# A graph network on one core: gathered groups summed with their one-hots as weights, a transpose back, and relation one-hots compared in PSUM

## The chip, the cores and the metric

The kernel runs on 1 core of one Trainium2 chip. The metric is device time in microseconds (us) from the first to the last instruction of one launch, lower is better. Engines are named as in the profile: PE is TensorE's matmuls and PEld its weight loads, DVE is VectorE, ACT ScalarE, POOL GpSimd, SP SyncE. L1403 is line 1403 of the kernel before.

## What is computed

6250 nodes with 128 features, 206250 edges sorted by destination, each edge with one of 5 relation types, each node with one of 3 types. Two stages of a graph network stand one after the other, each with a residual and a layer norm:

```python
# stage 0: two SAGE convolutions (mean over incoming edges)
x = layernorm(x + sage(relu(sage(x))))            # agg = segment_sum(x[src], dst) / degree
# stage 1: three relational convolutions
def rgcn_conv(x, src, dst, etype, W, root, bias):
    seg = dst * R + etype                          # R = 5
    agg = segment_sum(x[src], seg, n * R) / max(count, 1)
    return einsum('nrd,rdk->nk', agg.reshape(n, R, -1), W) + x @ root + bias
h = concat([x, node_emb[node_type]])               # 256 wide
h = relu(rgcn_conv(h, W1)); h = relu(rgcn_conv(h, W2)); h = relu(rgcn_conv(h, W3))
x = layernorm(x + h)
```

## The kernel before, in words

**Stages.** A preparation packs the edges; the SAGE stage builds dense 0/1 adjacency matrices and multiplies with them (to about 1480 us). The three relational convolutions follow (`conv_*`, called v = 0, 1, 2 here): v = 0 from about 1490 to 4090 us, v = 1 to about 5570 us, v = 2 to the end. Features are kept as three bf16 pieces whose sum is the fp32 value (`PIECES = 3`, `ROW` = 384 columns; in v = 0 a row has 3 more columns that name the node type).

**Gathered groups.** A group is 4 tiles of 128 edges. POOL gathers the source rows of each tile with one indirect DMA (L1403) into `messages`, a ring of `MESSAGES` = 6 groups; for group i it waits until `group_psum` says that group i-6 has been multiplied. DVE makes `group_hot` (L1670), a one-hot of 120 columns (24 destination nodes times 5 relations) per edge, 4 groups ahead. PE's `group(v, g)` multiplies, per tile and per piece, with the 128x128 piece as weights and the 120 one-hot columns as moving data: 12 matmuls (L1416) that add up in one of two banks (`SUM_BANKS_G` = 0 and 1), and in v = 0 four more with 3 columns of weights (L1420) for the node types. DVE's `add(v, g)` adds the bank into `sums` (L1692, in v = 0 also `type_sums`, L1691). PE's group i waits for the add of group i-2 (`sums_added`), since there are two banks. v = 0 has 403 groups, v = 1 and v = 2 have 235 each.

**Ticks.** Every engine runs its own loop over half ticks; two half ticks, a tick, belong to one group. On PE: in the even half `group`; in v = 0 one `build` in each half, in v = 1 and 2 the dense steps (about 11 in each half), then a step of `finish` where one is due. On DVE: in the even half `onehots(i + 4)` and `add`; in v = 0 in the odd half `dense_onehots`; then steps of `finish`. Nothing orders the engines but the semaphores.

**Dense part.** In v = 0 the kernel builds the dense relation matrices that v = 1 and 2 use for 21 of the 49 node tiles. A pair of nodes takes one `lo_dense_hot` (L1679, 128 columns) and one `rel_hot` (L1680, 490 columns: `iota_rel`, a row of f16 numbers in SBUF, compared with one number for each partition). `dense_onehots` makes a batch of 4 pairs in each tick from tick 2 on, 336 batches. PE's `build(j)` takes two pairs, a couple, with 2 matmuls (L1432) into `couple_banks[j % 2]`, which has two PSUM banks; there are two such sets, so `build(j)` waits for the eviction of couple j-2. ACT evicts a couple with one instruction (L1562). In v = 1 and v = 2 PE multiplies the stored matrices with 5145 matmuls of 384 columns in each convolution (L1454).

**Windows.** After every 256 nodes (a window; 25 in v = 0, 14 each in v = 1 and 2) DVE's `scale` multiplies the sums with the inverse counts (L1731, in v = 1 L1728) and clears them (L1738). In v = 0 SP then copies small rows (L1310), PE multiplies with the weights (L1499 to L1503, L1507, L1478), ACT and DVE make table rows. These steps are spread over the 12 half ticks after the window's begin (9 in v = 1 and 2).

**Banks.** 0 and 1: groups; 2 to 5: the two sets for couples, of which v = 1 and 2 use 2 and 3 for the dense sums, 4 as `WIDE_BANK`, 5 as `ROOT_BANK`; 6 and 7: tables.

Of the kernel before, what the change touches and what calls it, by code (L numbers as in the profile page):

```python
# [33 lines left out]
PIECES = 3  # L34
# [11 lines left out]
BATCH = 4  # L46
# [49 lines left out]
class Plan:  # L96
# [80 lines left out]
def resnorm_gnn(nc, a, out):  # L177
# [27 lines left out]
    with ctx:  # L205
        sem = lambda name: ctx.enter_context(nc.semaphore(name))
        low_banks = [ctx.enter_context(nc.psum_tensor(f"bank{n}", [P, 512], f32)) for n in range(2)]
        couple_banks = [ctx.enter_context(nc.psum_tensor(f"couple_bank{n}", [P, 2, 512], f32)) for n in range(2)]
        high_banks = [ctx.enter_context(nc.psum_tensor(f"bank{n}", [P, 512], f32)) for n in range(6, 8)]
        bank = low_banks + [pair[:, n, :] for pair in couple_banks for n in range(2)] + high_banks  # L210
# [12 lines left out]
        def lay(offset, *tensors):  # L223
# [88 lines left out]
        (lo_dense_hot, rel_hot, iota_rel, stage), stage_end = lay(  # L312
            types_end, ("lo_dense_hot", [P, 2, BATCH, P], bf16), ("rel_hot", [P, 2, BATCH, REL_COLS], bf16), ("iota_rel", [P, REL_COLS], f16),
# [885 lines left out]
        group_hot_made, group_psum, sums_added = sem("group_hot_made"), sem("group_psum"), sem("sums_added")  # L1199
        inverse_in, types_window_in = [sem(f"inverse_in{n}") for n in range(2)], [sem(f"types_window_in{n}") for n in range(2)]  # L1200
# [18 lines left out]
        SUM_BANKS_G, DENSE_BANKS, WIDE_BANK, ROOT_BANK, TABLE_BANKS = (0, 1), (2, 3), 4, 5, (6, 7)  # L1219
# [8 lines left out]
        couple_at = lambda half: half - 2 * (REL_TICK + 1)  # L1228
        emb_all, typed_all = emb_1[EMB_AT:EMB_AT + EMB_ROWS, 0:WIDE], type_scaled[EMB_AT:EMB_AT + EMB_ROWS, 0, :]
# [176 lines left out]
        def conv_tensor(pe):  # L1406
            def group(v, g):
                i = GROUPS_BEFORE[v] + g
                to = bank[SUM_BANKS_G[i % 2]]
                if i >= 2:  # L1410
                    pe.wait_ge(sums_added, i - 1)
                pe.wait_ge(group_hot_made, i + 1)
                pe.wait_ge(gathered[i % MESSAGES], 16 * GROUP * (i // MESSAGES + 1))
                for t in range(GROUP):
                    for piece in range(PIECES):
                        mm = pe.matmul(to[:, 0:GROUP_COLS], messages[:, i % MESSAGES, t, piece * P:(piece + 1) * P], group_hot[:, i % MESSAGES, t, :],  # L1416
                                       start=(t == 0 and piece == 0), stop=(t == GROUP - 1 and piece == PIECES - 1))
# [766 lines left out]
```

## Time and profile before

| | |
|---|---|
| median of 3 runs | 7054.39 us (7010.49 to 7070.67) |
| the profiled execution: time / span | 7036.35 us / 7034.5 us |
| busy share of the span | PE 69%, PEld 43%, DVE 35%, ACT 18%, POOL 53% |
| mean granted clock of PE | 0.838 of full |
| chain that ended last, by engine | PE 39%, another core or an unknown queue 15%, issue 10%, DVE 9%, ACT 2% |

The profile is of one execution. The busy times of POOL are those of its indirect DMA instructions, that is of writing the descriptors. "idle before, releaser" tells what ended an engine's idle time; "remote" or "another core or an unknown queue" means that the profile has no work item for what released it, "issue" that it shows no wait at all. Starts of matmuls are recorded, their ends are modelled.

### The profile page before, as it was taken

How to read it: one execution, taken by the hardware profiler on the slowest of the kernel's cores; microseconds unless marked ns; L12 is line 12 of the kernel's file. 1: busy time of each engine (PE TensorE's matmuls, PEld its weight loads, DVE VectorE, ACT ScalarE, POOL GpSimd, SP SyncE). 2: the span in 40 equal slices, each digit the busy share in tenths (PEclk: the TensorE clock that was granted, in tenths of full speed). 3: DMA queues.
4: the chain of work that ended last, by engine and by line, in shares of the span. 5: the costliest groups of instructions: out<-in, count | busy, mean ns of one | idle time of the engine just before them, and what ended most of it. 6: DMA issues, size and time to landing. Idle time of an engine off the chain costs nothing.

```text
span 7034.5 us, 91554 instructions
## 1 busy us (share of the span) xinstructions
PE 4854.0 (69%) x34588; PEld 2994.7 (43%) x34588; DVE 2473.5 (35%) x7467; ACT 1275.2 (18%) x2385; POOL 3718.2 (53%) x3576
## 2 busy tenths in 40 slices
PE   2777789955555555555554447878788788888887
PEld 1544556633333333333323334444444455554544
DVE  5766661124444444444442211111112211111112
ACT  2544440013333333333330000000000000000000
POOL 4000000047676677776676646666666566666665
PEclk6888889977777777777766669999999899999999
DMA  2222216544334434434343334554545444444443
GB/s 77 96 114 96 90 65 232 218 130 114 113 112 118 118 107 120 122 111 122 106 121 90 92 115 140 170 161 148 168 140 170 154 138 141 143 140 146 139 139 104
DMA packets 428454, 903.90 MB, mean 128 GB/s; under 512 B 71171, under 2 KB 335117, under 8 KB 406125
## 3 DMA queue, kind: packets, MB, share of 16 engines
q0 software_dynamic: 169216, 348.44, 18.5%
q1 hardware_dynamic: 129028, 454.04, 17.9%
q10 hardware_dynamic: 129768, 95.53, 4.3%
q8 instruction: 278, 4.55, 0.3%
q14 instruction: 164, 1.34, 0.1%
HBM read 692.22 MB, written 205.05 MB: 128 GB/s over the span
## 4 chain that ended last, share of the span: by engine, by line
PE 39%; another core or an unknown queue 15%; issue 10%; DVE 9%; ACT 2%; SPq 1%; DMA 1%; DVEq 1%; POOL 0%; ACTq 0%; POOLq 0%
PE couple_bank L1454 23%; PE bank L1416 6%; PE couple_bank L1432 3%; DVE rel_hot L1680 2%; PE bank L1478 2%; PE bank L1420 2%; PE bank L1501 1%; DVE lo_dense_hot L1679 1%; ACT stage L1562 1%; DVE scaled L1731 1%; SPq L1310 1%; DVE sums L1692 1%; DVE type_scaled L1731 1%; DMA type_scaled<-node_hot 1%
## 5 line engine op out<-in xcount | busy, mean ns | idle before, releaser
L1403 POOL DMA_INDIRECT messages<-table,src_rows x2552 | 2722.8, 1067 | 1323.0 <-issue 707.2
L1454 PE MATMUL couple_bank<-slices,pieces 128*128 128x384 fp8e4 x10290 | 1970.9, 336 | 339.3 <-issue 328.8
L1454 PEld LDWEIGHTS couple_bank<-slices,pieces 128*128 128x128 bf16 x10290 | 989.6, 100 | 1171.6 <-issue 662.7
L1403 POOL DMA_INDIRECT messages<-table,rel_rows x940 | 911.1, 969 | 547.9 <-issue 251.2
L1692 DVE TENSOR_TENSOR sums<-sums,bank 128x120 f32 x873 | 236.3, 271 | 2292.9 <-remote 1856.2
L1416 PE MATMUL bank<-group_hot,messages 128*128 128x120 bf16 x10476 | 822.0, 235 | 284.9 <-issue 165.9
L1432 PE MATMUL couple_bank<-rel_hot,lo_dense_hot 128*128 128x490 bf16 x1344 | 456.6, 461 | 717.9 <-DVE rel_hot L1680 432.0
L1416 PEld LDWEIGHTS bank<-group_hot,messages 128*128 128x128 bf16 x10476 | 730.9, 109 | 490.7 <-issue 331.1
L1562 ACT CAST stage<-couple_bank 128x980 fp8e4<-128x980 f32 x672 | 640.8, 978 | 1472.7 <-remote 705.8
L1384 POOL IOTA iota_rel_i<- 128x250 int32 (+1 forms) x2 | 1.5, 776 | 1354.9 <-DMA table<-typed_rows 1354.9
L1691 DVE TENSOR_TENSOR type_sums<-type_sums,bank 3x120 f32 x403 | 107.5, 267 | 1459.2 <-remote 761.7
L1432 PEld LDWEIGHTS couple_bank<-rel_hot,lo_dense_hot 128*128 128x128 bf16 x1344 | 108.7, 107 | 920.4 <-DVE rel_hot L1680 557.7
L880 PE MATMUL couple_bank<-adjacency,x_pieces 128*128 128x384 bf16 (+1 forms) x2499 | 486.4, 337 | 0.0
L1680 DVE TENSOR_SCALAR rel_hot<-iota_rel,rel_dense 128x490 bf16<-128x490 f16 x1344 | 456.5, 340 | 0.0
L880 PE MATMUL couple_bank<-adjacency,h_pieces 128*128 128x384 bf16 (+1 forms) x2499 | 398.9, 320 | 0.0
L1670 DVE TENSOR_TENSOR group_hot<-iota,group_code 128x480 bf16<-128x480 f16 x873 | 345.8, 397 | 1.6
L1679 DVE TENSOR_SCALAR lo_dense_hot<-iota,lo_dense 128x128 bf16<-128x128 f16 x1344 | 340.8, 254 | 0.1
L1501 PE MATMUL bank<-scaled,w 128*128 128x256 f32 (+1 forms) x500 | 216.4, 616 | 129.6 <-DVE type_scaled L1731 129.6
L880 PEld LDWEIGHTS couple_bank<-adjacency,h_pieces 128*128 128x128 bf16 x2499 | 238.4, 98 | 151.8 <-issue 3.8
L856 PE MATMUL bank<-q_hot,lo_hot 128*128 128x100 bf16 x1568 | 116.3, 223 | 246.7 <-DVE rd_hot L1060 203.1
L880 PEld LDWEIGHTS couple_bank<-adjacency,x_pieces 128*128 128x128 bf16 x2499 | 229.6, 102 | 128.9 <-issue 31.6
L1057 DVE TENSOR_TENSOR lo_hot<-iota,lo_code 128x1024 bf16<-128x1024 f16 x392 | 266.4, 680 | 45.2 <-PE bank L858 26.5
(269 smaller groups left out, 3650.4 us busy)
## 6 DMA issues: line engine op xcount, KB each, us to landing
slices<-relations_d SPq DMA_DIRECT2D x70, 1200.0 KB
slices<-relations_d SPq DMA_DIRECT2D x70, 1152.0 KB
adjacency_d<-adjacency SPq DMA_DIRECT2D x15, 4704.0 KB, 14.5
adjacency<-adjacency_d SPq DMA_DIRECT2D x15, 4704.0 KB, 15.0
relations_d<-stage ACTq DMA_DIRECT2D x84, 500.0 KB
messages<-table,src_rows POOLq DMA_INDIRECT x2552
relations_d<-stage ACTq DMA_DIRECT2D x84, 480.0 KB
inverse<-inverse_d SPq DMA_DIRECT2D x52, 640.0 KB
```

Source lines behind the costliest of these rows:

```text
L880: mm = pe.matmul(bank[SUM_BANKS[k % 2]][:, 0:cols], pieces[:, h, piece, :], adjacency[HALF[c]][:, h, 0:cols], start=(m == 0), stop=(m == N ...
L1057: vec.tensor_tensor(hot[:, i % 2, :, 0:cols].rearrange("p u (c t) -> p u c t", t=2), iota[:, 0:cols].rearrange("p (c t) -> p c t", t=2).un ...
L1403: pool.indirect_dma_start(messages[:, i % MESSAGES, t, 0:ROWS[v]], None, GATHERED[v], bass.IndirectOffsetOnAxis(ap=rows[:, e:e + 1], axis= ...
L1416: mm = pe.matmul(to[:, 0:GROUP_COLS], messages[:, i % MESSAGES, t, piece * P:(piece + 1) * P], group_hot[:, i % MESSAGES, t, :], start=(t ...
L1432: mm = pe.matmul(couple_banks[j % 2][:, q, 0:REL_COLS], lo_dense_hot[:, b % 2, m + q, :], rel_hot[:, b % 2, m + q, :], start=True, stop=True)
L1454: mm = pe.matmul(bank[DENSE_BANKS[K % 2]][:, 0:CHUNK], pieces[M % PIECE_RING][:, tile % PIECE_TILES, piece * P:(piece + 1) * P], slice_of_ ...
L1501: pe.matmul(to[half], w1[:, r, f_cols[half]], scaled[:, r, 0:cols], start=(r == 0), stop=False)
L1562: act.copy(to, from_banks, saturate=False).then_inc(rel_evicted, 1)
L1670: vec.tensor_tensor(group_hot[:, i % MESSAGES, :, :].rearrange("p k (c t) -> p k c t", t=2), iota16[:, 0:GROUP_COLS].rearrange("p (c t) -> ...
L1679: vec.tensor_scalar(lo_dense_hot[:, b % 2, m, :], iota16[:, :], lo_dense[:, b * BATCH + m:b * BATCH + m + 1], None, ALU.is_equal)
L1680: op = vec.tensor_scalar(rel_hot[:, b % 2, m, :], iota_rel[:, :], rel_dense[:, b * BATCH + m:b * BATCH + m + 1], None, ALU.is_equal)
L1692: vec.tensor_tensor(sums[:, ds(base, GROUP_COLS)], sums[:, ds(base, GROUP_COLS)], from_bank[:, 0:GROUP_COLS], ALU.add).then_inc(sums_added, 1)
```

## The change

- In `group` the operands change places: the 120 one-hot columns become the weights, and the whole row of a message (384 columns, in v = 0 387) the moving data. 4 matmuls instead of 12 (16 in v = 0). The result has one row for each of the 120 segments, and the three pieces side by side.
- A new DVE step `fold(v, g)` in the even half adds the three pieces into `folded` (one reduction of 120x384 to 120x128; in v = 0 also a copy of 3 columns). It frees the bank.
- A new PE step `turn(v, g)` in the odd half transposes `folded` into a new `TURN_BANK` = 4 (one fp32 transpose, two in v = 0).
- `add` moves from the even half to the odd half, and reads `TURN_BANK`. `turn` of group i waits for `fold` of i and for `add` of i-1.
- There is one set of two banks for couples instead of two: `build(j)` waits for the eviction of couple j-1.
- `iota_rel` becomes fp32 numbers in PSUM (bank 5) instead of f16 in SBUF.
- `windows_before` and `scale` count with `2 * g + 1`, as the add is half a tick later, and a window's matmuls in v = 2 wait for one more semaphore (`normed`), since bank 4 is now shared.

```diff
-        couple_banks = [ctx.enter_context(nc.psum_tensor(f"couple_bank{n}", [P, 2, 512], f32)) for n in range(2)]
+        couple_bank = ctx.enter_context(nc.psum_tensor("couple_bank", [P, 2, 512], f32))
...
+        iota_rel = bank[5][:, 0:REL_COLS]
...
                 if i >= 2:
-                    pe.wait_ge(sums_added, i - 1)
+                    pe.wait_ge(pieces_folded, i - 1)
...
+                width = ROW + (NODE_TYPES if v == 0 else 0)
                 for t in range(GROUP):
-                    for piece in range(PIECES):
-                        mm = pe.matmul(to[:, 0:GROUP_COLS], messages[:, i % MESSAGES, t, piece * P:(piece + 1) * P], group_hot[:, i % MESSAGES, t, :],
+                    mm = pe.matmul(to[0:GROUP_COLS, 0:width], group_hot[:, i % MESSAGES, t, :], messages[:, i % MESSAGES, t, 0:width], start=(t == 0), stop=(t == GROUP - 1))
+                mm.then_inc(group_psum, 1)
+
+            def turn(v, g):
+                i = GROUPS_BEFORE[v] + g
+                pe.wait_ge(pieces_folded, i + 1)
+                if i:
+                    pe.wait_ge(sums_added, i)
+                mm = pe.transpose(bank[TURN_BANK][:, 0:GROUP_COLS], folded[0:GROUP_COLS, i % 2, 0:FEAT], ident[0:GROUP_COLS, 0:GROUP_COLS])
                 if v == 0:
...
+                    mm = pe.transpose(bank[TURN_BANK][0:NODE_TYPES, TYPE_COLS:TYPE_COLS + GROUP_COLS], folded[0:GROUP_COLS, i % 2, FEAT:FEAT + NODE_TYPES], ident[0:GROUP_COLS, 0:GROUP_COLS])
+                mm.then_inc(group_turned, 1)
...
-                if j >= 2:
-                    pe.wait_ge(rel_evicted, j - 1)
+                if j:
+                    pe.wait_ge(rel_evicted, j)
...
-                    op = vec.tensor_scalar(rel_hot[:, b % 2, m, :], iota_rel[:, :], rel_dense[:, b * BATCH + m:b * BATCH + m + 1], None, ALU.is_equal)
+                    op = vec.tensor_scalar(rel_hot[:, b % 2, m, :], iota_rel, rel_dense[:, b * BATCH + m:b * BATCH + m + 1], None, ALU.is_equal)
...
+            def fold(v, g):
+                i = GROUPS_BEFORE[v] + g
+                vec.wait_ge(group_psum, i + 1)
+                if i >= 2:
+                    vec.wait_ge(group_turned, i - 1)
+                from_bank = bank[SUM_BANKS_G[i % 2]]
+                if v == 0:
+                    vec.tensor_copy(folded[0:GROUP_COLS, i % 2, FEAT:FEAT + NODE_TYPES], from_bank[0:GROUP_COLS, ROW:ROW + NODE_TYPES])
+                vec.tensor_reduce(folded[0:GROUP_COLS, i % 2, 0:FEAT], from_bank[0:GROUP_COLS, 0:ROW].rearrange("p (k f) -> p f k", f=FEAT), AX.X, ALU.add).then_inc(pieces_folded, 1)
...
-                vec.wait_ge(group_psum, i + 1)
+                vec.wait_ge(group_turned, i + 1)
...
-                from_bank = bank[SUM_BANKS_G[i % 2]]
+                from_bank = bank[TURN_BANK]
...
                             onehots(i + LEAD)
+                        fold(v, half // 2)
+                    if half % 2 == 1 and half < plan.half_ticks:
                         add(v, half // 2)
```

## Rows read from the trace of the kernel before

**Rows 1.** Four stretches: busy time of each engine (instructions), PE's granted clock, DMA
```profile
core 0: us, PE busy (x) PEld busy (x) DVE busy (x) ACT busy (x) POOL busy (x), PEclk, DMA share, GB/s
1490.00:3700.00 2210.00, 1202.59 (x7630) 721.36 (x7630) 1038.62 (x3930) 700.32 (x836) 1547.11 (x1366) 0.73 0.40 116
3770.00:4080.00 310.00, 131.71 (x950) 96.19 (x948) 71.53 (x191) 12.80 (x27) 203.01 (x201) 0.63 0.32 89
4160.00:5545.00 1385.00, 1117.61 (x7871) 656.73 (x7872) 249.85 (x627) 30.89 (x73) 906.34 (x935) 0.95 0.50 158
5590.00:6990.00 1400.00, 1156.07 (x8023) 695.66 (x8024) 251.12 (x719) 5.62 (x19) 918.82 (x933) 0.93 0.46 142
```

**Rows 2.** Waits of POOL, 1490 to 3700 us: us in total, times, longest
```profile
POOL messages L1403 <- issue: 388.5, 1273, 0.4
POOL messages L1403 <- PE bank L1420: 175.6, 53, 11.4
POOL messages L1403 <- remote: 98.8, 40, 4.3
```

**Rows 3.** The chain, 4160 to 5545 us: its shares by line
```profile
by line: PE couple_bank L1454 64.0%; issue 17.9%; PE bank L1416 11.7%; another core or an unknown queue 2.5%; PE bank L1522 0.8%; PE couple_bank L1521 0.6%; DVE h_wide L1785 0.5%; DVE scaled L1728 0.5%; DMA messages<-table,rel_rows 0.4%; DV
```

**Rows 4.** Timeline of DVE, v = 0: one whole tick (start, us)
```profile
2602.69 0.39 DVE L1670 TENSOR_TENSOR group_hot<-iota,group_code 128x480 bf16<-128x480 f16 x1
2603.01 0.26 DVE L1691 TENSOR_TENSOR type_sums<-type_sums,bank 3x120 f32 x1
2603.20 0.26 DVE L1692 TENSOR_TENSOR sums<-sums,bank 128x120 f32 x1
2603.39 0.23 DVE L1679 TENSOR_SCALAR lo_dense_hot<-iota,lo_dense 128x128 bf16<-128x128 f16 x1
2603.55 0.33 DVE L1680 TENSOR_SCALAR rel_hot<-iota_rel,rel_dense 128x490 bf16<-128x490 f16 x1
2603.81 0.23 DVE L1679 TENSOR_SCALAR lo_dense_hot<-iota,lo_dense 128x128 bf16<-128x128 f16 x1
...
2605.07 0.39 DVE L1670 TENSOR_TENSOR group_hot<-iota,group_code 128x480 bf16<-128x480 f16 x1
```

**Rows 5.** Timeline of POOL, v = 0: one DMA instruction beside a batch of one-hots, one without
```profile
2500.78 2.79 POOL L1403 DMA_INDIRECT messages<-table,src_rows  x1 [0.30 <-issue]
2503.87 0.95 POOL L1403 DMA_INDIRECT messages<-table,src_rows  x1 [0.30 <-issue]
```

**Rows 6.** Timeline, SAGE stage: three fp32 transposes, what follows them, and a DVE reader
```profile
1127.60 0.49 PE L887 MATMUL bank<-ident,x_T 128*128 128x128 f32 x3
1127.93 1.30 PE L880 MATMUL couple_bank<-adjacency,h_pieces 128*128 128x384 bf16 x7
1128.13 0.69 DVE L1124 BATCH_NORM_STATS2 stats<-bank 128x6 f32<-128x128 f32 x3 [2.70 <-PE bank L887]
```

**Rows 7.** Groups by line: line engine op xcount | busy us, mean ns | idle before
```profile
L1748 DVE TENSOR_TENSOR rest_w<-bank,table_rows 128x384 f32<-128x384 f32 x98 | 42.7, 473 | 24.8 <-ACT table_rows L1583 24.4
L1136 DVE TENSOR_SCALAR h_T<-bank,moments,rstd 128x128 f32<-128x128 f32 x49 | 17.2, 404 | 0.9 <-DVE rstd L1131 0.4
L1073 DVE TENSOR_REDUCE inv_deg<-count_row 128x48 f32<-128x240 f32 x131 | 52.2, 398 | 51.6 <-ACT count_row L975 51.0
L1785 DVE TENSOR_REDUCE h_wide<-scaled 128x256 f32<-128x1280 f32 x14 | 20.8, 1487 | 0.5
L1562 ACT CAST stage<-couple_bank 128x980 fp8e4<-128x980 f32 x672 | 640.8, 978 | 1472.7 <-remote 705.8 <-PE couple_bank L1432 647.2 <-issue 102.4
```

**Rows 8.** Timeline of DVE, v = 0: adds around one window
```profile
2609.18 0.28 DVE L1692 TENSOR_TENSOR sums<-sums,bank 128x120 f32 x1 [0.19 <-issue]
...
2611.06 2.49 DVE L1731 TENSOR_TENSOR scaled<-sums,inverse 128x1280 f32<-128x1280 f32 x1
...
2619.72 0.26 DVE L1692 TENSOR_TENSOR sums<-sums,bank 128x120 f32 x1
...
2633.48 0.26 DVE L1692 TENSOR_TENSOR sums<-sums,bank 128x120 f32 x1
...
2640.30 0.26 DVE L1692 TENSOR_TENSOR sums<-sums,bank 128x120 f32 x1
```

**Rows 9.** Timeline of PE, v = 1: groups and dense steps
```profile
4902.87 0.79 PE L1416 MATMUL bank<-group_hot,messages 128*128 128x120 bf16 x12
4903.50 3.74 PE L1454 MATMUL couple_bank<-slices,pieces 128*128 128x384 fp8e4 x22
4907.07 0.79 PE L1416 MATMUL bank<-group_hot,messages 128*128 128x120 bf16 x12
...
4915.32 0.79 PE L1416 MATMUL bank<-group_hot,messages 128*128 128x120 bf16 x12
```

**Rows 10.** Timeline of DVE, v = 1: the add of the group of 4915.32, and the next
```profile
4922.00 0.28 DVE L1692 TENSOR_TENSOR sums<-sums,bank 128x120 f32 x1 [8.76 <-remote]
...
4924.43 0.28 DVE L1692 TENSOR_TENSOR sums<-sums,bank 128x120 f32 x1 [1.82 <-remote]
```

**Rows 11.** Timeline of DVE, v = 1: a window
```profile
4893.32 1.43 DVE L1728 TENSOR_TENSOR scaled<-sums,inverse 128x1280 f32<-128x1280 f32 x1
...
4898.11 0.40 DVE L1670 TENSOR_TENSOR group_hot<-iota,group_code 128x480 bf16<-128x480 f16 x1
```

More of the change, by code:

```diff
@@ L153, in windows_before @@
     def windows_before(self, g):
-        return len([1 for at, (kind, _) in zip(self.begun, self.fins) if kind == "window" and at < 2 * g])
+        return len([1 for at, (kind, _) in zip(self.begun, self.fins) if kind == "window" and at < 2 * g + 1])
     def first_node(self, i):
@@ L207, in resnorm_gnn @@
         low_banks = [ctx.enter_context(nc.psum_tensor(f"bank{n}", [P, 512], f32)) for n in range(2)]
-        couple_banks = [ctx.enter_context(nc.psum_tensor(f"couple_bank{n}", [P, 2, 512], f32)) for n in range(2)]
-        high_banks = [ctx.enter_context(nc.psum_tensor(f"bank{n}", [P, 512], f32)) for n in range(6, 8)]
-        bank = low_banks + [pair[:, n, :] for pair in couple_banks for n in range(2)] + high_banks
+        couple_bank = ctx.enter_context(nc.psum_tensor("couple_bank", [P, 2, 512], f32))
+        bank = low_banks + [couple_bank[:, n, :] for n in range(2)] + [ctx.enter_context(nc.psum_tensor(f"bank{n}", [P, 512], f32)) for n in range(4, 8)]
         SIZE = {f32: 4, i32: 4, bf16: 2, f16: 2, f8: 1}
@@ L303, in resnorm_gnn @@
         (inverse, h_wide), _ = lay(FIN, ("inverse", [P, 2, WINDOW * RELATIONS], f32), ("h_wide", [P, 2, CHUNK], f32))
-        (sums, scaled, rest_w, messages, group_hot, root_part), all_end = lay(
+        (sums, scaled, rest_w, messages, group_hot, root_part, folded), all_end = lay(
             A0, ("sums", [P, RING_COLS], f32), ("scaled", [P, RELATIONS, WINDOW], f32), ("rest_w", [P, RELATIONS * FEAT], f32),
-            ("messages", [P, MESSAGES, GROUP, TYPED_ROW], bf16), ("group_hot", [P, MESSAGES, GROUP, GROUP_COLS], bf16), ("root_part", [P, NODES_PADDED], f32))
+            ("messages", [P, MESSAGES, GROUP, TYPED_ROW], bf16), ("group_hot", [P, MESSAGES, GROUP, GROUP_COLS], bf16), ("root_part", [P, NODES_PADDED], f32),
+            ("folded", [P, 2, FEAT + 4], f32))
         (type_sums, type_scaled, types_in, node_hot), types_end = lay(
@@ L1525, in finish @@
                         pe.wait_ge(scaled_made, WINDOWS_BEFORE[v] + w + 1)
+                        pe.wait_ge(normed, CHUNKS + i)
                         for r in range(RELATIONS):
@@ L1543, in conv_tensor @@
                         group(v, half // 2)
+                    if half % 2 == 1 and half < plan.half_ticks:
+                        turn(v, half // 2)
                     if v == 0:
@@ L1710, in scale @@
                 cols = window_cols(v, w)
-                after = max([g for g in range(PLANS[v].groups) if 2 * g <= PLANS[v].begun[PLANS[v].number["window", w]]])
+                after = max([g for g in range(PLANS[v].groups) if 2 * g + 1 <= PLANS[v].begun[PLANS[v].number["window", w]]])
                 vec.wait_ge(sums_added, GROUPS_BEFORE[v] + after + 1)
@@ L1850, in conv_vector @@
                             onehots(i + LEAD)
+                        fold(v, half // 2)
+                    if half % 2 == 1 and half < plan.half_ticks:
                         add(v, half // 2)
```

18 lines of the change are left out of this document (7 added, 11 removed).

## The prediction

> **What bounds the kernel now.** I read the page first, then the busy times of four stretches, then waits and the chain in them, and last timelines of single ticks. The reader is to see which loop a tick waits for. The relational convolutions take about 5500 of the 7034 us, and the change touches only them.
>
> v = 0 with its one-hot batches is the stretch 1490 to 3700 us [rows 1]. POOL has 1366 DMA instructions there, four for a group, so 341.5 groups in 2210 us: 6.47 us a tick. POOL's own part is 1547.11 / 1366 = 1.133 us busy and 388.5 / 1273 = 0.305 us of issue [rows 1, 2], four times 1.438 = 5.75 us. On top POOL stood still for 175.6 + 98.8 us because `group_psum` was not there [rows 2], 0.80 us a tick. DVE's own tick is much shorter: from one `group_hot` to the next, 2602.69 to 2605.07, it needs 2.38 us, of which the batch is 1.68 (four pairs at 0.42: 0.16 for the 128 columns, 0.26 for the 490), the add 0.38 and the one-hots 0.32 [rows 4]. To this comes what a window costs the loop of PE and DVE: three ticks of 10.54, 13.76 and 6.82 us, 31.1 in all, where three plain ones would be 7.1 [rows 8]. 24 us over some 16.5 groups are 1.45 us a tick. So that loop needs 3.83 us and POOL 5.75: POOL sets the pace, and the ring of 6 messages nearly carries the windows.
>
> v = 1 and v = 2 have 935 and 933 DMA instructions in 1385 and 1400 us, 5.93 and 6.00 us a tick [rows 1], though PE's recorded work repeats after 4.2 us (4902.87, 4907.07) [rows 9], and POOL's four instructions take 4 x (906.34 / 935 + 0.305) = 5.10 us. The difference is a thing that I can see but not explain: signals of PE arrive late. The group whose matmuls are recorded at 4915.32 is added by DVE only at 4922.00, after 8.76 us of waiting for something that the profile has no item for; the next comes 2.43 us later [rows 9, 10]. PE's load does not seem to be the reason, for at 3770 to 4080 us, where a tick has 16 short matmuls and nothing else, a tick is 310 / 50.25 = 6.17 us as well [rows 1]. So I expect nothing from fewer matmuls as such. The chain of v = 1 puts 64% on the dense matmuls and 17.9% on issue [rows 3], which is this same delay seen from PE.
>
> **Group matmuls.** Removed: 12 matmuls of 120 columns, 0.63 us together (4902.87 to 4903.50) [rows 9]. Added: 4 of 384 columns; 22 of that size fill 4907.07 - 4903.50 = 3.57 us, 0.162 each, 0.65 in all [rows 9]. That is no gain on PE at the full clock. In v = 0 the 4 matmuls of the node types go away; PE is not what its ticks wait for.
>
> **Turn.** Three fp32 transposes of 128 columns take 1127.93 - 1127.60 = 0.33 us, 0.11 each [rows 6]: 0.22 in v = 0, 0.11 else; in v = 0 the granted clock is 0.73 on average [rows 1], about half of the time at the low level, so 0.33. In v = 1 and 2 PE's tick grows by 0.65 + 0.11 - 0.63 = 0.13 us; over 470 ticks 61 us if PE sets them, nothing if POOL does. The chain is on PE for much of it, but part of that is delay, so I take half: +30 us.
>
> **Fold.** No row has this reduction. The reductions shown take 398 ns for 240 columns in and 1487 for 1280 [rows 7], 1.05 ns a column, so 384 columns give 0.55 us, 0.48 without the 0.07 that overlaps the next instruction [rows 4]. The copy of 3 columns goes by the 3x120 add, 0.19 [rows 4]. Fold: 0.67 us in v = 0, bounds 0.4 (the 240-column row) to 0.9.
>
> **rel_hot from PSUM.** Bounds: nothing changes (0.26 net) to the 128-column tensor_scalar from PSUM, 0.404, plus 362 columns at 473 / 384 ns [rows 7], 0.85, net 0.78. I take the PSUM row of 384 columns scaled up, 0.473 x 490 / 384 = 0.60, net 0.53, because its size is nearest. That adds 4 x (0.53 - 0.26) = 1.08 us to each tick with a batch.
>
> **What POOL gets back.** A DMA instruction beside a batch lasted 2.79 us and the next 0.95 [rows 5]. The mean is 1.133 with batches and 203.01 / 201 = 1.010 without [rows 1]. If the new comparison leaves POOL alone, its tick falls from 5.75 to 4 x (1.010 + 0.305) = 5.26 us at best. The Trainium skill (SBUF — State Buffer, Who interferes with whom) says why: a DVE instruction in a two-port mode and a GpSimd one shut each other out, and an operand in PSUM can't use such a mode. By that rule alone v = 0 would gain 4 x 0.123 = 0.49 us a tick; the row on the 2.79 us agrees with it.
>
> **The added waits.** The add used to need one crossing, PE to DVE, with two banks of slack. Now each tick has group, fold, turn, add in a row. DVE does nothing between fold and add, so the round trip lies open: 0.20 from the end of transposes to a DVE reader (1127.93 to 1128.13) [rows 6], about as much again or less on the way out, for which I take 0.06, and the turn itself: 0.06 + 0.33 + 0.20 = 0.59 us. DVE's tick becomes 2.38 + 1.08 + 0.67 + 0.59 = 4.72, with windows 6.17 us. That is more than POOL's 5.26 (or 5.75): in v = 0 DVE and PE become the bound. Behind the waiting turn on PE stand the next build, the next group and hence `group_psum`, for which POOL waits. On top come the late signals. They cost POOL 0.80 us a tick now; a loop that has no slack can't cost less than part of it. I take 0.60: 6.77 against 6.47, +0.30 x 341.5 = +102 us.
>
> **Couples.** Builds are half a tick apart, over 2 us, and an eviction takes 0.978 us [rows 7] plus two short signals, so one set of banks is enough: 0 us. If ticks sank to 2.4 us as in the bursts of [rows 4] it would bind; they no longer can.
>
> **Windows in v = 1 and 2.** DVE is away from 4893.32 to 4898.11, 4.8 us [rows 11], then one-hots and fold, 0.8, after an add of 0.3: turn comes some 6.1 us after the last one where PE needs 4.3. 1.8 us for 14 windows is 25 us, in v = 2 about 20. Part of it hides under delays that are there anyway: half, +23 us.
>
> **Sum.** 102 + 30 + 23 = +155 us on the profiled 7036 us: 7191. The median of the runs shown is 7054, 18 above the profiled one, so 7209, say 7210 us.
>
> **Rivals.** (a) *The lock on POOL is what counts.* If the comparison from PSUM is cheap and the round trip stays hidden, the DVE loop is about 2.38 + 0.67 + 0.3 + 1.45 = 4.8 us, POOL stays the bound at 5.26 + 0.80 = 6.06, -0.41 x 341.5 = -140 us: 6914; if the delays shrink too, down to 6780. The SBUF page's rule speaks for it, and so does the row of 2.79 us; DVE's sum speaks against it. (b) *Signals late twice.* In v = 1 POOL halts about once for two groups: twice 5.93 us [rows 1] less eight instructions of 0.96 + 0.30 us leaves a halt of 1.8 us. If turn's second crossing lets only one through, each tick has the whole halt of some 1.8 us instead of half: +0.89 x 470 = +418, and the same over 60 ticks of v = 0, +54: with the +155 about 7680. It decides once the second signal comes more than a group's 5 us after the first. For it: the 8.76 us wait [rows 10]. (c) *Nothing moves:* DVE's new loop ends level with POOL's present one and the late signals go on as they do: 6984 to 7125.
>
> **Chances.** Forecast (above 7125) 0.40, (b) 0.12, (c) 0.20, (a) 0.28. A run of this kernel can tell about 1% from no change; faster by over 1% 0.28, within 0.20, slower 0.52. The forecast's own range is 7125 to 7330. The range to hold 8 in 10 takes in (a) down to 6830 and the dear ends of both prices (rel_hot 0.78, fold 0.9: 1.2 us more a tick, +400) up to 7500; outside are the bottom of (a) and most of (b).
>
> **What would show it.** rel_hot at about 600 ns and the reduction at about 550; POOL's instructions near 1.01 us in v = 0, with more idle time before them; ticks of 6.8 us in v = 0; DVE's wait before the add short and regular; v = 1 and v = 2 at 5.9 to 6.1 us a tick. Wrong if the late signals vanish with the longer matmuls, or if rel_hot keeps 330 ns.

## The result and the profile after

| | before | after |
|---|---|---|
| median of 10 runs | 7049.55 us | 7239.09 us |
| lowest and highest | 7010.49 to 7070.83 | 7228.7 to 7257.8 |
| the profiled execution: time / span | 7036.35 / 7034.5 us | 7227.51 / 7225.7 us |
| busy share PE, DVE, ACT, POOL | 69%, 35%, 18%, 53% | 72%, 48%, 18%, 50% |

The changed kernel takes 1.0273 times as long as the one before, 95% interval 1.0252 to 1.0294: 190 us more, where 155 were forecast. The first and last gathers of each convolution in the two traces say where: v = 0 grew from 2598.8 to 2773.8 us, v = 1 from 1391.3 to 1396.7, v = 2 from 1409.5 to 1410.4. Nearly the whole loss, 175 of 191 us by the two spans, is v = 0's; the stretches between the convolutions take 9 us more together.

The busy times of four stretches after, which answer to [rows 1] (columns as there; the first stretch is the part of v = 0 with batches, the second its end, then v = 1 and v = 2):
```profile
core 0: us, PE busy (x) PEld busy (x) DVE busy (x) ACT busy (x) POOL busy (x), PEclk, DMA share, GB/s
1490.00:3860.00 2370.00, 1489.40 (x4236) 657.89 (x4236) 1702.29 (x4560) 715.87 (x831) 1391.87 (x1355) 0.60 0.37 107
3960.00:4250.00 290.00, 137.47 (x432) 82.35 (x432) 98.09 (x279) 12.80 (x27) 193.76 (x193) 0.61 0.33 92
4330.00:5715.00 1385.00, 1114.20 (x6195) 677.92 (x6196) 367.92 (x845) 30.01 (x72) 911.44 (x932) 0.92 0.51 158
5780.00:7180.00 1400.00, 1156.94 (x6403) 712.25 (x6404) 374.97 (x948) 5.62 (x19) 923.04 (x933) 0.93 0.46 142
```
With four DMA instructions to a group the first row is 2370 / (1355 / 4) = 7.00 us a tick, where [rows 1, 2] gave 6.47. POOL's instruction fell from 1.133 to 1391.87 / 1355 = 1.027 us, and yet POOL is slower: it now stands still for 1.79 us a tick instead of 0.80, as its waits in that stretch say (us in total, times, longest), beside those of [rows 2]:
```profile
POOL messages L1405 <- PE bank L1418: 468.0, 103, 16.7
POOL messages L1405 <- issue: 372.6, 1182, 1.0
POOL messages L1405 <- remote: 137.9, 70, 6.1
```
The chain of the same stretch shows who it waits for. DVE's comparison heads it:
```profile
by line: DVE rel_hot L1691 23.4%; issue 14.6%; PE couple_bank L1440 7.5%; DVE lo_dense_hot L1690 6.3%; another core or an unknown queue 5.9%; PE bank L1509 3.5%; PE bank L1418 3.5%; SPq L1312 2.6%; DVE sums L1713 2.6%; PE bank L1486 2.5%; P
```
The groups by line that answer to the prices of the prediction (busy us, mean ns | idle before). The comparison, the reduction, its copy, the eviction and the two transposes:
```profile
L1691 DVE TENSOR_SCALAR rel_hot<-bank,rel_dense 128x490 bf16<-128x490 f32 x1344 | 953.3, 709 | 0.0
L1702 DVE TENSOR_REDUCE folded<-bank 120x128 f32<-120x384 f32 x873 | 478.4, 548 | 1332.0 <-remote 766.9
L1701 DVE COPY folded<-bank 120x3 f32<-120x3 f32 x403 | 59.3, 147 | 211.4 <-remote 110.7 <-PE bank L1418 67.6 <-issue 32.4
L1573 ACT CAST stage<-couple_bank 128x980 fp8e4<-128x980 f32 x672 | 655.5, 975 | 1630.0 <-PE couple_bank L1440 1086.3 <-issue 356.0 <-remote 187.3
L1427 PE MATMUL bank<-ident,folded 120*128 120x120 f32 x873 | 313.3, 359 | 708.2 <-DVE folded L1702 496.5 <-issue 210.8
L1429 PE MATMUL bank<-ident,folded 120*3 120x120 f32 x403 | 151.6, 376 | 0.0
```
One plain tick of v = 0, which answers to [rows 4]: the timeline of DVE, then that of PE for the same time.
```profile
2643.70 0.27 DVE L1712 TENSOR_TENSOR type_sums<-type_sums,bank 3x120 f32 x1 [0.86 <-PE bank L1429]
2643.90 0.26 DVE L1713 TENSOR_TENSOR sums<-sums,bank 128x120 f32 x1
...
2646.64 0.71 DVE L1691 TENSOR_SCALAR rel_hot<-bank,rel_dense 128x490 bf16<-128x490 f32 x1
2647.28 0.39 DVE L1681 TENSOR_TENSOR group_hot<-iota,group_code 128x480 bf16<-128x480 f16 x1
2647.60 0.14 DVE L1701 COPY folded<-bank 120x3 f32<-120x3 f32 x1
2647.67 0.53 DVE L1702 TENSOR_REDUCE folded<-bank 120x128 f32<-120x384 f32 x1
2649.27 0.27 DVE L1712 TENSOR_TENSOR type_sums<-type_sums,bank 3x120 f32 x1 [1.07 <-PE bank L1429]
```
```profile
2648.26 0.46 PE L1427 MATMUL bank<-ident,folded 120*128 120x120 f32 x1
2648.51 0.41 PE L1429 MATMUL bank<-ident,folded 120*3 120x120 f32 x1
```
The tick takes 2649.27 - 2643.70 = 5.57 us. DVE is busy or waits for its own round trip from end to end: adds 0.39, batch 3.19, one-hots 0.32, fold 0.60 (2647.60 to 2648.20), then 1.07 us until the transposes are there, of which 0.06 pass before PE starts, 0.66 in the two transposes, 0.35 on the way back. The last of these is longer than usual: the tick before waited 0.86 us (first line of the fence), so did 214 of the 333 ticks with a batch (0.85 to 0.90), and the median way back is 0.14. With 0.86 the tick is 5.36 us. There is nothing left to shorten in a burst: a tenth of the ticks with a batch take 5.36 us or less (starts of the sums add) and half of them 5.43 or less, where before it was 2.38 and 5.26. And four POOL instructions with their issue are 4 x (1.027 + 372.6 / 1182) = 5.37 us. The two loops are level, so there is next to no slack to catch up in what a window costs. What it costs is in the two adds around it, 25.0 us apart (DVE), with the matmuls that `turn` stands behind (PE):
```profile
2577.45 0.26 DVE L1713 TENSOR_TENSOR sums<-sums,bank 128x120 f32 x1
...
2602.28 0.27 DVE L1712 TENSOR_TENSOR type_sums<-type_sums,bank 3x120 f32 x1 [12.05 <-PE bank L1429]
2602.47 0.26 DVE L1713 TENSOR_TENSOR sums<-sums,bank 128x120 f32 x1
```
```profile
2594.66 1.22 PE L1507 MATMUL bank<-type_scaled,emb 18*128 18x256 f32 x2 [3.39 <-DMA type_scaled<-node_hot]
2595.81 4.63 PE L1509 MATMUL bank<-scaled,w 128*128 128x256 f32 x10
...
2601.71 0.33 PE L1427 MATMUL bank<-ident,folded 120*128 120x120 f32 x1
```

### The profile page after: what moved, and what is told of

The parts are those of the page before. It is cut to its first block, busy times and chain, and to the rows that moved or that the text cites. A ratio compares the mean times of both kernels' runs of the same rounds, so it can differ in the third digit from the quotient of the medians.

```text
span 7225.7 us, 79931 instructions
## 1 busy us (share of the span) xinstructions
PE 5179.9 (72%) x27268; PEld 2968.8 (41%) x27268; DVE 3453.0 (48%) x8743; ACT 1296.0 (18%) x2385; POOL 3588.3 (50%) x3576
## 4 chain that ended last, share of the span: by engine, by line
PE 31%; DVE 20%; another core or an unknown queue 14%; issue 9%; DVEq 1%; SPq 1%; ACT 1%; DMA 1%; POOL 0%; ACTq 0%; POOLq 0%
PE couple_bank L1462 15%; DVE rel_hot L1691 8%; PE bank L1418 5%; PE bank L1427 3%; PE couple_bank L1440 2%; DVE folded L1702 2%; DVE lo_dense_hot L1690 2%; DVE group_hot L1681 2%; PE bank L1509 1%; DVE sums L1713 1%; PE bank L1486 1%; DVE scaled L1752 1%; SPq L1312 1%; DVEq L1706 1%
## 5 line engine op out<-in xcount | busy, mean ns | idle before, releaser
L1405 POOL DMA_INDIRECT messages<-table,src_rows x2552 | 2584.0, 1013 | 1643.6 <-issue 694.7
L1702 DVE TENSOR_REDUCE folded<-bank 120x128 f32<-120x384 f32 x873 | 478.4, 548 | 1332.0 <-remote 766.9
L1440 PE MATMUL couple_bank<-rel_hot,lo_dense_hot 128*128 128x490 bf16 x1344 | 613.6, 555 | 629.7 <-DVE rel_hot L1691 302.5
L1418 PE MATMUL bank<-messages,group_hot 128*120 128x384 bf16 (+1 forms) x3492 | 962.7, 412 | 52.5 <-DMA messages<-table,src_rows 36.0
L1691 DVE TENSOR_SCALAR rel_hot<-bank,rel_dense 128x490 bf16<-128x490 f32 x1344 | 953.3, 709 | 0.0
L1427 PE MATMUL bank<-ident,folded 120*128 120x120 f32 x873 | 313.3, 359 | 708.2 <-DVE folded L1702 496.5
L1418 PEld LDWEIGHTS bank<-messages,group_hot 128*120 128x120 bf16 x3492 | 598.6, 172 | 348.0 <-issue 182.6
L880 PE MATMUL bank<-adjacency,x_pieces 128*128 128x384 bf16 (+1 forms) x2499 | 485.8, 337 | 0.0
L880 PE MATMUL bank<-adjacency,h_pieces 128*128 128x384 bf16 (+1 forms) x2499 | 398.9, 320 | 0.0
L880 PEld LDWEIGHTS bank<-adjacency,h_pieces 128*128 128x128 bf16 x2499 | 238.4, 98 | 151.8 <-issue 3.8
```

Source lines behind the costliest of these rows:

```text
L880: mm = pe.matmul(bank[SUM_BANKS[k % 2]][:, 0:cols], pieces[:, h, piece, :], adjacency[HALF[c]][:, h, 0:cols], start=(m == 0), stop=(m == N ...
L1405: pool.indirect_dma_start(messages[:, i % MESSAGES, t, 0:ROWS[v]], None, GATHERED[v], bass.IndirectOffsetOnAxis(ap=rows[:, e:e + 1], axis= ...
L1418: mm = pe.matmul(to[0:GROUP_COLS, 0:width], group_hot[:, i % MESSAGES, t, :], messages[:, i % MESSAGES, t, 0:width], start=(t == 0), stop= ...
L1427: mm = pe.transpose(bank[TURN_BANK][:, 0:GROUP_COLS], folded[0:GROUP_COLS, i % 2, 0:FEAT], ident[0:GROUP_COLS, 0:GROUP_COLS])
L1440: mm = pe.matmul(couple_bank[:, q, 0:REL_COLS], lo_dense_hot[:, b % 2, m + q, :], rel_hot[:, b % 2, m + q, :], start=True, stop=True)
L1691: op = vec.tensor_scalar(rel_hot[:, b % 2, m, :], iota_rel, rel_dense[:, b * BATCH + m:b * BATCH + m + 1], None, ALU.is_equal)
```

## Experiments

The kernel before took 7050 us in the runs of the result, and 7033, 6947, 7043 and 6941 us in four further groups of runs (e1 to e4; e5 to e8; e9 to e11; e12). So each ratio is to the kernel before of its own group. e12, whose v = 0 is that of the kernel before, has ticks 1.7% shorter there (6.36 us against 6.47). Theory 1 is that of the prediction. "Halt" is POOL's waits for `group_psum` (those named PE and remote) in 1490 to 3700 us (in the changed kernel to 3860), a tick. e9 and e10 stand in their own section.

| run | edit | median | ratio to before (95%) | DVE's shortest tenth of ticks | tick in v = 0 | POOL instruction | halt |
|---|---|---|---|---|---|---|---|
| before | | 7050 | | 2.38 | 6.47 | 1.133 | 0.80 |
| e11 | before, iota_rel fp32 in SBUF | 7018 | 0.9973 (0.9952 to 0.9993) | 2.97 | 6.48 | 1.125 | 0.85 |
| e3 | before, one set | 7091 | 1.0082 (1.0059 to 1.0106) | 3.63 | 6.66 | 1.108 | 1.12 |
| e1 | after, iota_rel f16 in SBUF | 7107 | 1.0102 (1.0043 to 1.0161) | 3.85 | 6.53 | 1.095 | 1.01 |
| e2 | before, one set, iota_rel in PSUM | 7099 | 1.0077 (1.0056 to 1.0098) | 3.89 | 6.69 | 1.023 | 1.54 |
| e4 | after, add behind the batch | 7092 | 1.0068 (1.0044 to 1.0091) | 4.42 | 6.59 | 1.037 | 1.33 |
| after | | 7239 | 1.0273 (1.0252 to 1.0294) | 5.36 | 7.00 | 1.027 | 1.79 |
| e12 | before, half rows in v = 1, 2 | 6956 | 1.0018 (0.9996 to 1.0039) | 2.38 | 6.36 | 1.121 | 0.74 |
| e8 | e5, add behind the batch | 6987 | 1.0066 (1.0038 to 1.0094) | 2.92 | 6.36 | 1.086 | 0.88 |
| e5 | fold and turn alone | 7017 | 1.0104 (1.0067 to 1.0140) | 3.61 | 6.37 | 1.095 | 0.84 |
| e6 | e4, banks handed over singly | 7150 | 1.0298 (1.0267 to 1.0330) | 4.42 | 6.82 | 1.045 | 1.48 |
| e7 | after, group matmuls twice in v = 1, 2 | 7202 | 1.0370 (1.0345 to 1.0395) | 5.35 | 7.00 | 1.024 | |

The rows from e12 on belong to the two faster groups.

### e1: the comparison undone

```diff
-        iota_rel = bank[5][:, 0:REL_COLS]
+        (lo_dense_hot, rel_hot, iota_rel, stage), stage_end = lay(..., ("iota_rel", [P, REL_COLS], f16), ...
```


> The changed kernel with one part undone: iota_rel is again a row of f16 numbers in SBUF. Theory 1 (DVE's own work and the open round trip set the ticks of v = 0): a rel_hot step falls from 0.64 to 0.26 us net, a tick of DVE by 1.5 us, from 5.4 to 3.9 us, below POOL's 5.75; v = 0 goes back to about the pace of before, so 7239 - 165 = about 7075 us (7040 to 7110). Theory 2 (fold, turn and the second crossing cost what was lost, the comparison not): the time stays at 7200 to 7240 us.

7107 us, 132 below the changed kernel (120 by the ratios), and 3 us inside the top of what theory 1 expected. Theory 1 holds: with the cheap comparison v = 0 goes from 7.00 to 6.53 us a tick. The traced execution took 7071 us, the shortest of four that went up to 7133, so a typical tick is somewhat longer. The row of its stretch 1490 to 3700 us shows DVE's busy share down from 72% to 56% and PE's clock back at 0.72:
```profile
1490.00:3700.00 2210.00, 1279.84 (x4244) 601.51 (x4244) 1227.90 (x4571) 716.65 (x833) 1481.38 (x1353) 0.72 0.40 115
```

### e2 and e3: the comparison and the one set, each without fold and turn

```diff
 # e3, e2
-                if j >= 2:
-                    pe.wait_ge(rel_evicted, j - 1)
+                if j:
+                    pe.wait_ge(rel_evicted, j)
 # e2 alone
+        iota_rel = bank[5][:, 0:REL_COLS]
```


> The kernel before with two parts of the change alone: iota_rel as fp32 in bank 5 and, to have that bank free, one set of two banks for couples. Theory 1: DVE's tick grows from 2.4 to 3.9 us, with windows 5.3 us, and stays below POOL, whose DMA instructions fall from 1.13 to about 1.01 us: v = 0 gets faster by up to 0.49 us a tick, the time is 6890 to 7000 us. Theory 2b (every microsecond of DVE in v = 0 counts, since the late signals leave no slack): +1.5 us x 336 ticks, slower, 7200 us or more.

> The kernel before with one part of the change alone: one set of two banks for couples. Theory 1: builds are over 2 us apart and an eviction takes 0.98 us, so nothing: 7050 us within 35. Rival (the second set lets PE run ahead when signals come late): 7080 to 7150 us.

e3 is a miss: the one set costs 58 us by itself, where I expected nothing. e2 costs the same, 66 us, so the comparison from PSUM adds 8 us by the medians and nothing by the ratios: rival 2b with its 7200 us falls, and so does the gain that theory 1 left open. POOL did get what the forecast's rival (a) promised, 1.108 to 1.023 us an instruction, 0.34 us a tick, but its halts grew by 0.42:
```profile
POOL messages L1403 <- issue: 349.5, 1143, 0.4
POOL messages L1403 <- PE bank L1420: 304.3, 59, 13.3
POOL messages L1403 <- remote: 205.6, 119, 3.8
```
Why the one set costs is in PE's waits for the eviction, 1490 to 3700 us, first of the kernel before, then of e3:
```profile
PE couple_bank L1432 <- ACT stage L1562: 144.5, 51, 11.2
```
```profile
PE couple_bank L1431 <- ACT stage L1561: 512.4, 250, 16.9
```
An eviction is 0.975 us, so a wait of 16.9 us is no eviction. The timelines of PE, POOL, ACT and DVE of e3 show one of 10.66 us:
```profile
2602.85 1.00 PE L1431 MATMUL couple_bank<-rel_hot,lo_dense_hot 128*128 128x490 bf16 x2
2614.51 1.00 PE L1431 MATMUL couple_bank<-rel_hot,lo_dense_hot 128*128 128x490 bf16 x2 [10.66 <-ACT stage L1561]
```
```profile
2609.70 0.96 POOL L1402 DMA_INDIRECT messages<-table,src_rows  x1 [0.30 <-issue]
2613.67 0.96 POOL L1402 DMA_INDIRECT messages<-table,src_rows  x1 [3.02 <-remote]
```
```profile
2613.48 0.97 ACT L1561 CAST stage<-couple_bank 128x980 fp8e4<-128x980 f32 x1 [11.24 <-remote]
```
```profile
2613.54 0.27 DVE L1690 TENSOR_TENSOR type_sums<-type_sums,bank 3x120 f32 x1 [13.07 <-remote]
```
PE's matmuls for the couple end at 2603.85. Yet ACT begins to evict them at 2613.48, DVE adds the group at 2613.54 and POOL goes on at 2613.67: three engines are released within 0.2 us, 2.8 us after POOL fell silent (2610.66). These look like the late signals of [rows 10]. They hit every engine that waits for PE, not DVE and POOL alone, and with one set PE itself soon waits for the echo of its own signal. What holds them back no run settles. That POOL was issuing is not enough. In the same trace ACT starts on the couple before 0.04 us after its matmuls' end (2601.23), in the middle of an instruction of POOL:
```profile
2600.23 1.00 PE L1431 MATMUL couple_bank<-rel_hot,lo_dense_hot 128*128 128x490 bf16 x2 [3.65 <-issue]
2600.88 0.96 POOL L1402 DMA_INDIRECT messages<-table,src_rows  x1 [0.30 <-issue]
2601.27 0.97 ACT L1561 CAST stage<-couple_bank 128x980 fp8e4<-128x980 f32 x1 [1.09 <-issue]
```

### e4: the round trip hidden

```diff
-                    if half % 2 == 1 and half < plan.half_ticks:
-                        add(v, half // 2)
                     if v == 0 and half % 2 == 1 and 0 <= half // 2 - REL_TICK < REL_BATCHES:
...
                         dense_onehots(half // 2 - REL_TICK)
+                    if half % 2 == 1 and half < plan.half_ticks:
+                        add(v, half // 2)
```


> The changed kernel with DVE's add moved behind the batch of one-hots in the same half tick, so that the way fold, turn, add no longer lies open. Theory 1: about 1.0 us of DVE's wait goes in each of 336 ticks; POOL's 6.06 us a tick are the floor, so v = 0 falls from 7.1 to 6.1 to 6.4 us a tick and the time is 6900 to 7010 us. Rival (the ticks are set by windows and late signals, the wait only comes back elsewhere): 7200 to 7240 us.

7092 us, 148 below the changed kernel (144 by the ratios), but 80 above the top of what I expected. The round trip does lie behind the batch now: DVE's shortest ticks fall from 5.36 to 4.42 us, by 0.94 of the 1.0 expected. The mean tick falls by 0.41 only, as the halts shrink from 1.79 to 1.33 us and not to 0.80.

### e5 and e8: fold and turn alone

Both other parts are undone, and `turn` writes back into the group's own bank, whose sums `fold` has just read; e8 moves the add as e4 does.
```diff
-                mm = pe.transpose(bank[TURN_BANK][:, 0:GROUP_COLS], folded[...], ident[...])
+                mm = pe.transpose(bank[SUM_BANKS_G[i % 2]][:, 0:GROUP_COLS], folded[...], ident[...])
```


> The changed kernel with the other two parts undone: iota_rel in SBUF and two sets of banks for couples; the transposes go back into the bank that the fold has just read, so that no further bank is needed. What is left of the change is group, fold, turn and the late add. Theory 1b (the parts cost by themselves: one set 58 us, fold and turn the 16 us by which e1_iota_sbuf lies above e3_before_one_set): 7033 + 16 = about 7050 us (7020 to 7080). Rival (fold and turn cost the 74 us that e1_iota_sbuf showed, whatever the sets): 7090 to 7120 us.

> e5_fold_turn_alone with DVE's add moved behind the batch, as in e4_add_after_batch. Theory 1b: DVE's tick is some 3.9 us there with the open wait and 2.9 without, both below POOL's 5.75, so little: 7020 to 7060 us, 0 to 30 us below e5_fold_turn_alone. Rival (ticks after a window run at the loop's own pace and every microsecond there counts, as the one set's cost suggests): 40 us or more below e5_fold_turn_alone.

e5 is 1.04% above before, 72 us (47 to 97 by the interval), e8 46 us. The rival of e5 comes nearer than my 16 us, and e5's ratio is that of e1, which has one set. Beside fold and turn the one set costs nothing that can be measured, though the two intervals leave room for some 50 us either way. In v = 0 fold and turn are nearly free: e5 has 6.37 us and e8 6.36 us a tick where e12, with the v = 0 of the kernel before and in a group as fast, has 6.36 us. The stages by first and last gather put the rest of e5's 62 us over e12 (spans 7014.9 and 6952.4) at 12 in v = 0, 16 between the convolutions, 23 and 11 in v = 1 and 2, where e12 gathers half the bytes; e8 has 3, 9, 10 and 0. e1 and the changed kernel show only 5 in v = 1 against the kernel before. Single profiled executions don't place these 10 to 30 us firmly, and where this part of the loss lies stays open. e8 is 29 us below e5 by the medians, inside theory 1b's 0 to 30; but their v = 1, where the code is the same, differs by 14 us too.

### e6: two banks handed over one by one

```diff
-            act.copy(to, from_banks, saturate=False).then_inc(rel_evicted, 1)
+            for q in range(2):
+                act.wait_ge(rel_psum, 2 * j + q + 1)
+                from_bank = couple_bank[:, q, 0:REL_COLS].rearrange("p (c d) -> p c d", d=2)
+                act.copy(stage[:, u % 2, :, 4 * m + 2 * q:4 * m + 2 * q + 2], from_bank, saturate=False).then_inc(rel_evicted, 1)
```


> e4_add_after_batch, and each of the two banks of the one set is handed over by itself: ACT evicts them with two instructions instead of one, PE's second matmul waits for the second alone. Theory 1b: the cost of the one set goes, 7091 - 58 = about 7033 us (7000 to 7060), and lower, down to 6950 us, if POOL's shorter instructions (1.04 instead of 1.13 us) then count. Rival (the one set costs nothing where the tick is over 4.4 us anyway): 7080 to 7100 us.

A miss: 7150 us, against 7092 for e4 in a slower group. The edit changed a price that I took for proportional. Evicting half the columns is dearer than evicting all of them, by line:
```profile
L1572 ACT CAST stage<-couple_bank 128x490 fp8e4<-128x490 f32 x1344 | 1465.0, 1257 | 771.1 <-PE couple_bank L1440 496.4 <-remote 211.1 <-issue 61.8
```
That is 2 x 1.26 = 2.5 us a couple against 0.975, 5.0 us a tick: ACT became a third loop at the pace of the others. In the timelines an eviction undisturbed is 1.08 us (four in 4.31). So e6 says nothing on whether the one set still costs at ticks of 4.4 us; e1 beside e5, whose shortest ticks are 3.6 to 3.9 us, finds no cost, within some 50 us.

### e7: more work for PE in v = 1 and v = 2

```diff
-                for t in range(GROUP):
+                for t in list(range(GROUP)) * (2 if v else 1):
```


> The changed kernel with the four group matmuls of every tick of v = 1 and v = 2 done twice (the second pass starts the sum anew, so nothing is left out). It adds 4 x 0.162 = 0.65 us to each of 470 ticks of PE. Theory 3 (POOL with its late signals sets the ticks there, PE has slack): 7239 to 7300 us, ticks of 5.95 to 6.1 us. Rival (PE sets them, as the share of the chain says): 7239 + 0.65 x 470 = about 7545 us. My forecast's half would be about 7390 us.

7202 us, below the changed kernel's own 7239, though in a faster group. The two convolutions take 1372.7 and 1394.3 us, no more than in e5, e6 and e8 of the same group (1386.6 to 1400.2 and 1398.5 to 1409.4). PE's 0.65 us a tick cost nothing: the rival with its +305 us falls, and with it my half. The stretch 4345 to 5725 us shows what happened to PE's busy time:
```profile
4345.00:5725.00 1380.00, 1199.13 (x7249) 779.15 (x7250) 376.71 (x864) 32.32 (x76) 911.56 (x934) 0.99 0.50 159
```
The granted clock is 0.99 where the changed kernel has 0.92 there, so 153 us of added matmuls (235 x 0.65) lengthen PE's busy time by only some 85 us. The ratio to before, 1.0370, is above the changed kernel's 1.0273 because the kernel before is faster in this group and v = 0 of the changed kernel is not: its ticks are 7.00 us in both.

### e9, e10 and e12: what POOL's halts are not

```diff
-MESSAGES = 6
+MESSAGES = 5          # e9; 7 in e10
-    ROWS = [TYPED_ROW, ROW, ROW]
+    ROWS = [TYPED_ROW, ROW // 2, ROW // 2]          # e12, with the tables seen as twice as many rows
```


> The kernel before with a ring of 5 messages instead of 6. Theory 4 (the ring is what carries POOL over windows and late signals, so what delays PE and DVE costs as soon as the ring is run down): POOL stands still longer everywhere, 0.3 to 0.8 us a tick more than its 0.8 to 1.0, the time is +250 to +600 us. Rival (POOL's halts are a fixed price of each signal, whatever the depth): within 40 us of before.

> The kernel before with a ring of 7 messages; to make room, lo_dense_hot and iota_rel lie where the SAGE weights and preparation numbers were, and one block less of table rows is held in v = 1. Theory 4: POOL's halts fall, 0.1 to 0.5 us a tick, v = 0 most of all: 6800 to 6970 us if before is 7033. Rival: within 40 us of before.

> The kernel before with half of the bytes in each gathered row of v = 1 and v = 2: the indirect DMAs are as many, with 128 rows each, but a row is 192 columns (384 bytes) instead of 384 columns, so the sums there are not the reference's; everything else is issued as before. It asks what POOL's halts of 0.97 to 1.00 us a tick there are, which neither the ring's depth (5, 6, 7) nor 0.65 us more of PE moved. Theory 5 (they are the landing of the gathered bytes: what comes after POOL waits for data on the way): ticks fall from 5.93 and 6.01 us towards POOL's own 5.1, by 0.4 to 0.85 us, and the time by 190 to 400 us. Rival (they are a price of the signals or of the instructions, not of the bytes): ticks of 5.8 to 6.1 us, the time within 60 us of before.

7028, 7040 and 6956 us, 0.9978 (0.9957 to 1.0000), 1.0001 (0.9982 to 1.0019) and 1.0018 of their own kernels before: neither the depth of the ring nor half of the gathered bytes moves the time. Theories 4 and 5 fall. In v = 1 POOL's waits of the kernel before (4160 to 5545 us), of e9 (4180 to 5565) and of e10 (4185 to 5565) are the same row three times:
```profile
POOL messages L1403 <- remote: 222.5, 111, 4.1
```
```profile
POOL messages L1403 <- remote: 217.7, 109, 4.0
```
```profile
POOL messages L1409 <- remote: 216.9, 107, 5.1
```
One halt of 2.0 us for about two groups, whatever the ring. Together with e3's release of three engines soon after POOL fell silent, this would fit signals of PE that are held back while POOL issues, so that a deeper ring only lets POOL issue longer before it must stop for them. It is a guess that no run tests, and it can't be the whole rule, as the eviction at 2601.27 in e3 shows.

### e11: type or place

```diff
-            types_end, (...), ("iota_rel", [P, REL_COLS], f16),
+        (iota_rel,), iota_end = lay(SAGE_W, ("iota_rel", [P, REL_COLS], f32))
```


> The kernel before with iota_rel as fp32 in SBUF instead of f16; two sets of banks for couples stay. It tells the operand's type from its place in PSUM, and doses DVE without the one set. If the type alone makes the price, rel_hot takes about 0.71 us as in the changed kernel and POOL's instructions fall to 1.02 to 1.04 us; if PSUM makes it, rel_hot stays near 0.34 us and POOL at 1.13 us. For the time, theory 1: POOL keeps the pace, within 60 us of before, or faster where POOL's instructions get shorter; rival (each microsecond of DVE counts): +1.5 us x 336 = +500 us at the dear price.

Both halves count. By line:
```profile
L1684 DVE TENSOR_SCALAR rel_hot<-iota_rel,rel_dense 128x490 bf16<-128x490 f32 x1344 | 642.2, 478 | 0.0
```
From one instruction to the next the comparison takes 0.26 us for f16 in SBUF [rows 4], 0.38 for fp32 in SBUF and 0.64 for fp32 in PSUM. POOL's instruction stays at 1.125 us with fp32 in SBUF and falls to 1.023 only with PSUM (e2): it is the place that sets POOL free. 0.5 us more of DVE in each tick cost nothing, 7018 us. That is the one kernel of the study that is a shade faster than before (0.0007 to 0.0048 of it), too little to build on.

## Why the prediction was right

**What was right.** The loop of DVE and PE came to set the pace of v = 0: e1 and e4 each take one piece out of that loop and each gets back 120 to 150 of the 190 us. The reduction (548 ns against 550), POOL's instruction (1.027 against 1.010), the start of `turn` (0.06 us) and the direction of every part of v = 0 came out.

**rel_hot.** 0.64 us net where I took 0.53; the row of 384 columns scaled up was too low, the dear bound was 0.78. Four of them are 0.43 us a tick more than I had. The Trainium skill (VectorE: DVE Perf Modes, Why PSUM operands drop a tier) says that an operand in PSUM keeps fp32 at one element a cycle, and its tier table gives fp32 in SBUF two; 0.64 against 0.38 us agrees in direction, less than twofold.

**Turn and the way back.** 0.86 us in most ticks where I took 0.59, 0.27 a tick more (the tick drawn above has 1.07). The two transposes took 0.66 and not 0.33, the return 0.14 and not 0.20. 259 of 333 pairs ran at the lower level of the granted clock, half of full, where the median pair takes 0.66; the 74 at full clock take 0.43. At the 0.73 that I priced with, the pair would have been about 0.55 (an estimate, the mean of the two), so the larger part of the miss is mine: the 0.11 of [rows 6] is the spacing of transposes, and the last one's end comes later than the next start. The rest is the clock, 0.60 in the stretch. Why it was granted less the rows don't say: PE was busy for 54% of its stretch before and for 63% after.

**Fold.** 0.60 against 0.67. So DVE's bare tick was 5.36 us where the sum had 4.72, 0.64 too low (+0.43 + 0.27 - 0.07, and rounding).

**Windows and late signals.** I put 1.45 + 0.60 = 2.05 us on top; 7.00 less 5.36 is 1.64. Here the sum was too high, by 0.41 us, and by luck this error made up for two thirds of the one before: 6.77 forecast, 7.00 measured. (A window's 24 us I spread over 16.5 groups; 403 groups and 25 windows make it 16.1, 1.49 us a tick and not 1.45.) Of the change in v = 0 I had 102 us, and it was 175.

**v = 1 and v = 2.** I gave them 30 + 23 us; the stages grew by 5.4 and 0.9. The step that failed is "I take half" of PE's growth: e7 shows that five times as much PE work is free there. The stages' growth leaves at most some 6 of the windows' 23 us. The stretches between the convolutions, which I left out, took 9 us, perhaps because the last group's fold, turn and add stand in a row before the next stage can begin. So the sum misses 73 us of v = 0 and these 9, and has 47 too many here: 35 in all. That 155 came so near to 190 is in part luck: without the two errors that point the other way, the 0.41 us a tick and these 47 us, the sum would have been further off.

**Couples at 0 us.** As far as the runs can tell right in this kernel (e1 beside e5), for the reason that the prediction names, ticks too long for it to bind: in 1490 to 3860 us PE's waits for the eviction come to less in total than the 144.5 us of the kernel before with its two sets.
```profile
PE couple_bank L1440 <- ACT stage L1573: 92.5, 127, 3.7
```
But by itself the edit is a loss of 58 us (e3), and not only in bursts: I priced the wait with an eviction and two short signals, where the signals are late ones.

**The rivals.** (a) was half right: POOL's instruction shortens as it says, in e2 too, and the gain turns into halts. The page of the Trainium skill named with it (SBUF — State Buffer, Who interferes with whom) agrees with the instruction's time, 1.125 us beside a comparison from SBUF (e11) and 1.023 beside one from PSUM (e2), but no gain followed for the kernel. (b) didn't come: two crossings cost v = 1 and 2 nothing like 1.8 us. (c) would have held for kernels with one or two parts of the change (e1, e2, e3, e5, e8) and for the whole change with the add moved (e4): all lie within 1.1% of before.

**What makes 190 out of parts of 50 to 70.** The parts don't add up. The comparison from PSUM costs 0 to 8 us where fold and turn are absent (e3 to e2), and 120 to 132 where they are there (e1 to the changed kernel). In the first rows of the table the tick moves little while DVE's shortest tick grows from 2.38 to 4.42 us (from 6.47 to at most 6.69), and it jumps by 0.41 for the last 0.94 (e4 to the changed kernel), where DVE's loop meets POOL's own 5.37. That is the whole case: slack is spent almost for nothing until the loops are level, and then a good part of each microsecond is paid, 0.3 to 0.45 of it here. How much of that comes by way of PE's lower clock (0.60, against 0.72 in e1 and 0.70 in e4) no run separates.

## To carry over

Sum a loop's work against the pace of the loop that bounds it, and ask how far the faster one can still catch up after a disturbance: parts that are free or cheap one at a time (0 to 1%) were 2.7% together here, since together they brought DVE's shortest tick level with POOL's. Where a round trip between two engines must be added, put work that is there anyway between its ends; moving one call behind the batch gave some 145 of 190 us back. Before you give up a second buffer, look for the longest wait that the first one covers, not for the mean duration of its consumer.

## What I had not expected of the hardware

- In e3 signals of PE reached ACT, DVE and POOL within 0.2 us of each other, 2.8 us after POOL's last DMA instruction and almost 10 us after the matmuls' recorded end. POOL's halts in v = 1, one for about two groups, stay near 2.0 us with a ring of 5, 6 or 7 groups and at 1.8 to 1.9 with half the bytes (remote 195.9 us, 103 times, in e12) or with 0.65 us more of PE's work (186.2 us, 101 times, in e7). Why is open.
- An eviction of 128x490 fp32 from PSUM to fp8 took 1.08 to 1.26 us, one of 128x980 0.975. The long one writes runs of four bytes, the short one of two; whether that is the reason was not tried.
- More matmuls cost less than their own time where the clock rises: the granted clock of v = 1 rose from 0.92 to 0.99 when the group matmuls were done twice (e7), and fell from 0.73 to 0.60 in v = 0 of the changed kernel, where PE's busy share was 63% and not 54%.
- The same code differs by 1.6% between groups of runs (6941 to 7050 us), while the ticks of the changed v = 0 were 7.00 us in both groups that have it, so a ratio measured in one group does not carry to another exactly.
